# Cross attention and a routed expert layer: the place of the expert weight loads in SP's order

### Which function is being tuned?

```python
x = x + tanh(g_xattn) * attention(layernorm(x), ctx, ctx)      # Wq, Wk, Wv, Wo with biases
xt = layernorm(x).reshape(4096, 512)
probs = softmax(xt @ router_w + router_b)
gate, idx = max(probs), argmax(probs)                          # per token
e_out = xt @ expert_w[idx] + expert_b[idx]                     # expert_w: 8 x 512 x 512 f32
x = x + tanh(g_ffn) * gate * e_out
```

### What does the change do?

All eight W items now follow the last block's 3SK in SP's list, in the order W0 W1 W6 W2 W3 W4 W5 W7. W items exist only from the last block on, and items marked `^` do not exist there, so what runs behind them in that block is DR0, DR1, ~RW2 and ~RW3. W4, W5 and W7 leave the closing list. The other engines' lists stay.

```diff
 ORDER = {
     "SP": [
-        "^DC0 ~RW0 ~RW1 ^DC2 ^DC1 W0 ^DC3 ~DR2 ~DR3 ^DX0 3SQ ^DX1 3SK ^DX2 ^DX3 DR0 DR1 ^0SQ ^0SK ~RW2 W1 W6 ~RW3",
-        "^1SQ W2 ^1SK W3 ^2SQ ^2SK",
+        "^DC0 ~RW0 ~RW1 ^DC2 ^DC1 ^DC3 ~DR2 ~DR3 ^DX0 3SQ ^DX1 3SK W0 W1 W6 W2 W3 W4 W5 W7 ^DX2 ^DX3 DR0 DR1 ^0SQ",
+        "^0SK ~RW2 ~RW3 ^1SQ ^1SK ^2SQ ^2SK",
     ],
...
 CLOSING = {
     "SP": [
-        "~DR2 ~DR3 W4 W5 W7 EB ~RW0 ~RW1 ~RW2 ~RW3",
+        "~DR2 ~DR3 EB ~RW0 ~RW1 ~RW2 ~RW3",
     ],
```

### What does the profiler show before the change?

How to read it: one execution, slowest core, us unless ns; L and a number is a source line. 1 busy time by engine, 2 the same in 40 slices (tenths; PEclk the granted TensorE clock), 3 DMA queues, 4 the chain that set the end, 5 groups by cost and what they waited for, 6 DMA issues and landing times.

```text
span 1244.3 us, 18124 instructions
## 1 busy us (share of the span) xinstructions
PE 1133.0 (91%) x5656; PEld 739.5 (59%) x5656; DVE 772.9 (62%) x1652; ACT 544.5 (44%) x760; POOL 628.3 (50%) x414
## 2 busy tenths in 40 slices
PE   4598889999999999999999999999999996898895
PEld 4465446655765576557655765576557653776673
DVE  4434743685568556865686568556864665777563
ACT  3224644364436443554364436443644356322341
POOL 0014583377336733673367337733773376754552
PEclk8689889998999899999999999899999996799998
DMA  5323322333234323432333234223422328343441
GB/s 170 93 52 86 85 69 52 103 108 81 52 95 111 86 52 95 111 86 52 94 111 86 59 96 120 69 62 93 120 69 68 109 64 279 111 145 121 142 135 46
DMA packets 72844, 119.33 MB, mean 96 GB/s; under 512 B 19822, under 2 KB 20846, under 8 KB 72624
## 3 DMA queue, kind: packets, MB, share of 16 engines
q1 hardware_dynamic: 64464, 98.96, 28.8%
q0 software_dynamic: 6240, 18.68, 4.8%
q10 hardware_dynamic: 2048, 0.53, 0.2%
HBM read 50.42 MB, written 18.66 MB: 56 GB/s over the span
## 4 chain that ended last, share of the span: by engine, by line
PE 65%; DVE 19%; issue 7%; POOL 3%; ACT 2%; DMA 2%; SPq 1%; another core or an unknown queue 0%; DVEq 0%; ACTq 0%; POOLq 0%
PE jb L448 27%; PE jb L489 8%; PE hb L479 7%; PE sc L636 7%; DVE maxima L810 7%; PE sc L469 6%; POOL psum_keys L1066 2%; PE jb L577 2%; PE jb L502 2%; PE jb L562 1%; DVE xn_lo L855 1%; PE hb L624 1%; DVE rt L847 1%; PE jb L569 1%; PE jb L517 1%
## 5 line engine op out<-in xcount | busy, mean ns | idle before, releaser
L810 DVE TENSOR_REDUCE maxima<-jb 128x1 f32<-128x512 f32 x512 | 330.3, 684 | 134.6 <-PE jb L489 132.9
L1066 POOL TENSOR_TENSOR psum_keys<-psum_keys,probs 128x1024 f32<-128x1024 f32 x128 | 302.3, 2380 | 62.9 <-ACT probs L674 62.9
L674 ACT ACTIVATE probs<-sc 128x1024 f32<-128x1024 f32 x256 | 257.3, 1023 | 131.9 <-PE hb L479 55.3
L1066 POOL TENSOR_TENSOR psum_keys<-probs 128x1024 f32<-128x1024 f32 x64 | 151.1, 2380 | 292.3 <-ACT probs L674 292.3
L489 PE MATMUL jb<-k_stack,q_stack 96*128 96x512 f32 x512 | 205.5, 458 | 28.0 <-issue 6.7
L489 PEld LDWEIGHTS jb<-k_stack,q_stack 96*128 96x128 f32 x512 | 95.8, 197 | 154.0 <-DVE maxima L810 50.5
L469 PE MATMUL sc<-q_stack,k_stack 98*128 98x512 f32 x512 | 166.1, 419 | 4.8 <-ACT probs L674 3.6
L479 PE MATMUL hb<-probs,values 128*32 128x512 f32 x1024 | 140.3, 621 | 0.0
L469 PEld LDWEIGHTS sc<-q_stack,k_stack 98*128 98x128 f32 x512 | 92.5, 195 | 47.0 <-ACT probs L674 24.7
L636 PE MATMUL sc<-e_hi,heads_hi 128*128 x156 | 66.9, 429 | 5.2 <-issue 2.6
L698 ACT ACTIVATE q_hi<-jb,bias 128x512 fp32r<-128x512 f32 x32 | 22.0, 686 | 100.8 <-PE jb L448 100.8
(11 more groups left out here) (239 smaller groups left out, 2065.4 us busy)
## 6 DMA issues: line engine op xcount, KB each, us to landing
k_stack<-k_hi SPq DMA_DIRECT2D x256, 64.0 KB, 2.0
q_stack<-q_hi SPq DMA_DIRECT2D x256, 64.0 KB, 2.0
stage<-in_x SPq DMA_DIRECT2D x63, 256.0 KB, 2.9
stage<-in_ctx SPq DMA_DIRECT2D x32, 256.0 KB, 3.2
k_stack<-k_lo SPq DMA_DIRECT2D x128, 64.0 KB, 2.0
q_stack<-q_lo SPq DMA_DIRECT2D x128, 64.0 KB, 2.0
e_lo<-in_L_ffn_expert_w SPq DMA_DIRECT2D x8, 1024.0 KB, 8.5
rows<-row SPq DMA_DIRECT2D x30, 257.5 KB
```

What stands on the lines that cost most here:

```text
L674: nc.scalar.activation(probs[:, kt % 2, 2 * h2:2 * h2 + 2, :], sc[:, 2 * h2:2 * h2 + 2, :], ACT.Exp, scale=SCALE).then_inc(s["exp_done"], 1)
L810: nc.vector.tensor_reduce(maxima[g % 2][:, n:n + 1], jbs[j][:], AX.X, ALU.max).then_inc(s["mx_done"], 1)
L1066: nc.gpsimd.tensor_tensor(psum_keys[:, two, :], in0, probs[:, kt % 2, two, :], ALU.add)\
```

### How long did it take before?

| What | Value |
|---|---|
| time, median of 3 (lowest to highest) | 1246.36 us (1246.0 to 1247.05) |
| profiled execution's own time | 1246.03 us |
| its span | 1244.3 us |
| mean granted TensorE clock | 0.944 |
| busy: PE, DVE, POOL, ACT | 91%, 62%, 50%, 44% |
| chain that ended last: PE, DVE, issue, POOL | 65%, 19%, 7%, 3% |
| e_lo loads | 8 of 1024 KB, median 8.5 us from issue to landing |

### What did the forecast say?

It took GpSimd's sums of the probabilities in the last attention block as setting the pace. To the 1246.36 us of before it added 9 us for late stage tiles, other terms about nothing: 1255.4 us, between 1252.0 and 1259.0.

### Faster or slower?

Change in run time: +0.82%.

The changed kernel took 1252.37 us in the median of 42 runs (1245.19 to 1260.62), and the kernel before 1241.66 us in 42 runs beside it. The ratio is 1.0082, 95% interval 1.0066 to 1.0098: 0.82% slower, which on the 1246.36 us of before is 10.2 us (8.2 to 12.2). Single runs of one kernel spread over 15 to 17 us, so a level says less than the ratio. The profiled execution took 1257.24 us, with a span of 1255.5 us (before: 1246.03 and 1244.3) and a mean clock of 0.952.

What follows compares the result with a forecast made beforehand.

Steps and rivals of the forecast that it cites:

- The tiles would land near 1034 us: Last attention block, SP's queue: eight loads end near 1033 us, the two stage tiles (0.52 MB, 1.4 us) land near 1034.
- to get under way: Start of the eight weight loads in SP's queue: about 1.5 us allowed after their issue at 1008.65 us.
- The accumulations would start 9 us late, near 1036.7 us: Last head group: after GpSimd's two bias additions of 2.52 us, accumulations start near 1036.7 instead of 1027.77 us.
- Late maxima: Row of maxima, sent at 1020.8 us on another queue: may land late in the traffic, but hides under the 9 us.
- Little would be won back from earlier weights: First expert conversions on ScalarE: they stand behind the last group's work and found their weights landed, so little is won.
- The rest of the closing part would follow unchanged: After the accumulations: all hangs on them; traffic gone after 1045 us may give back a few tenths, clock cost as much.

### Why the prediction had the direction and the main wait right, and which step failed

The change made the kernel 0.82% slower, 10.2 us (8.2 to 12.2). The main cause is that the two x tiles for the residual of the last block are served behind 8 MB of expert weights in SP's queue: they land at 1034.0 us instead of 1012, and GpSimd, which has to add the bias to them before the last head group's sums, stands idle 10.36 us. In the profiled execution the last group's sums end 9.6 us later by it, counted from the end of the group before, and the first expert matmul follows another 2.9 us later, which the forecast did not have. Sending the same two tiles late in the kernel before, behind a router row and two of the weight loads, with the DMA engines idle while the maxima travel, made it 1.2% slower (0.8% to 1.6%, four runs), so that this alone is enough for the loss. It does not follow that early tiles restore the time: a second delay, of the maxima, stands behind it, as said below.

- **The tiles would land near 1034 us** (8.39 MB at 371 GB/s and 1.4 us for the tiles): they landed at 1034.0 us. The order in the queue held, and the rate in that stretch was 384 GB/s. That the time fits so well is partly luck: the first load was issued at 1007.11 us and not at 1008.65, and from there to the landing passed 26.9 us, not 25.5. The 1.5 us "to get under way" had no row behind it; in the changed kernel the engines moved 143 GB/s from 1009.0 to 1009.5 us and reached 348 only in the half microsecond after, some 2.4 us behind the first issue. The Trainium skill, in "DMA: Bandwidth & Descriptors", section "Queues, rings and completion order", says that each DMA engine takes the descriptors of a ring in order and goes round between queues by packets. The trace fits both: the tiles, 256 KB each and in the same queue, took 12.2 us from issue to landing, the maxima, 8 KB each and from another queue, 5.3 us.
- **The accumulations would start 9 us late, near 1036.7 us**: they started at 1036.55 instead of 1027.77 us, 8.8 us late. Counted from the end of the group before, which came 0.9 us earlier in this execution, it is 9.6 us.
- **Late maxima (the largest scores, sent on ScalarE's queue) would hide under that**: they did. The exp that the accumulations need ended at 1032.2 us (1027.7 before), while GpSimd was still waiting for the tiles. Uncovered they are not small: with the tiles sent first and all loads behind them the kernel was still 0.56% slower (0.30% to 0.82%), because TensorE waited 3.2 us for them and GpSimd then 6.15 us.
- **Little would be won back from earlier weights**: that part held. They changed none of the conversions' waits, and with the loads split around the short transfers the time was 1.0020 (0.9994 to 1.0046) of the kernel before, so no gain was seen from having them early.
- **The rest of the closing part would follow unchanged, traffic gone from after 1045 us giving back a few tenths and the clock costing as much**: this is the step that failed, a term put at about nothing. The stretch from the last accumulation to the first expert matmul became 43.1 us from 40.3, 2.9 us longer, although 3 MB had gone from it. The rows show a wait that was not there before.

The wait is for the fourth gather of token rows. In the changed kernel it is issued by GpSimd at 1074.57 us, SP sends the 2 MB load of the expert biases at 1076.18 us, and ScalarE has the gathered rows at 1083.84 us, 9.3 us after the gather's start (rows of the timelines of GpSimd, SP and ScalarE, here and below):

```profile
1074.57 2.98 POOL L1098 DMA_INDIRECT tiles_room<-rows,max_rows  x1 [0.16 <-issue]
1076.18 0.33 SPq L425 DMA_DIRECT2D eb_all<-in_L_ffn_expert_b  x1
1079.66 0.80 ACT L767 ACTIVATE tiles_room<-tiles_room 128x512 f32<-128x512 f32 x1
1083.84 0.81 ACT L767 ACTIVATE gbo<-tiles_room 128x512 f32<-128x512 f32 x1 [3.38 <-DMA tiles_room<-rows,max_rows]
1084.56 0.58 ACT L773 ACTIVATE heads_hi<-hb 128x512 fp32r<-128x512 f32 x1
```

In the kernel before, the biases went out after the gather's issue was over, and ScalarE did not wait for the transfer:

```profile
1064.37 2.83 POOL L1098 DMA_INDIRECT tiles_room<-rows,max_rows  x1 [0.16 <-issue]
1068.99 0.34 SPq L425 DMA_DIRECT2D eb_all<-in_L_ffn_expert_b  x1
1070.63 0.80 ACT L767 ACTIVATE tiles_room<-tiles_room 128x512 f32<-128x512 f32 x1
1072.27 0.81 ACT L767 ACTIVATE gbo<-tiles_room 128x512 f32<-128x512 f32 x1 [0.84 <-issue]
1072.99 0.58 ACT L773 ACTIVATE heads_hi<-hb 128x512 fp32r<-128x512 f32 x1
```

Counted from the end of the last accumulation, two shifts of 1.5 us brought the two together: the biases went out after 25.7 us instead of 27.3, and the gather after 24.1 instead of 22.6, mainly since the third gather's issue took 2.84 us instead of 0.96. The late gather alone does not explain the loss. In the kernel with the two tiles late and the loads at their old places it came after 23.9 us, the biases 2.84 us behind it instead of 1.61, the rows were in use 6.5 us after its start, and the stretch was 40.2 us:

```profile
1069.73 2.98 POOL L1098 DMA_INDIRECT tiles_room<-rows,max_rows  x1
1072.57 0.34 SPq L425 DMA_DIRECT2D eb_all<-in_L_ffn_expert_b  x1
1076.20 0.81 ACT L767 ACTIVATE gbo<-tiles_room 128x512 f32<-128x512 f32 x1 [0.58 <-DMA tiles_room<-rows,max_rows]
```

A kernel with all eight loads behind a router row shows what the changed one does: gather at 1059.29, biases at 1059.94, rows in use 8.7 us after the gather's start, ScalarE waiting 2.86 us, and also 43.1 us for the stretch. In the kernel before and in the three other orders that were run (tiles ahead of the loads, tiles late, loads split), the biases come 2.8 us or more after that gather's start and the stretch is 38.8 to 40.3 us. No run moved the biases alone, so that their load delays the gather is read from the traces and not shown by a run.

The absolute time forecast, 1255.4 us, stands 3 us above the 1252.37 measured, for another reason: beside the changed kernel the kernel before came out at 1241.66 us, not at the 1246.36 us that the sum started from. In differences the forecast was 9.0 us and the outcome 10.2 us, whose interval of 8.2 to 12.2 holds the forecast. With a term of 2.9 us missing, that closeness is in part luck.

### What carries over to other kernels?

In these runs a bulk load had two costs: its own landing, and the delay of the short transfers that came behind it in its queue or beside it in another. Before loads are moved early, list the short transfers of the next bytes-over-rate microseconds (here 8.4 MB at 380 GB/s, 22 us) with the time of their first use, and leave gaps for those that have less slack. And ask first whether anyone waits for the load: here no engine on the chain did, so there was nothing to win.

### What did the runs show of the hardware?

- A short DMA from ScalarE's queue, two rows of 8 KB, took 5.3 us instead of 1.8 us with the 16 engines full of SP's loads, in both kernels that sent it then. The tiles behind the loads in SP's own queue, 256 KB each, took 12.2 us: another queue spared most of that wait, but not the traffic.
- SP itself was held up: eight issues of 1 MB loads took 14.70 us, the first three 0.45 to 0.51 us each, the longest 5.88 us.
- Issuing a gather on GpSimd took 1.0 to 1.2 us, but 2.7 to 3.0 us when one of VectorE's weight subtractions (L832) was running as it began (1.46 us where the subtraction had 0.4 us left); it then ended 0.8 to 1.1 us after the subtraction. In the changed kernel the third gather met one, and not in the kernel before:

```profile
1070.25 2.84 POOL L1098 DMA_INDIRECT tiles_room<-rows,max_rows  x1 [0.16 <-issue]
```

```profile
1061.92 0.96 POOL L1098 DMA_INDIRECT tiles_room<-rows,max_rows  x1 [0.16 <-issue]
```

The third gather ended at 1073.09 us, 0.84 us after the end of the subtraction of 2.48 us that had begun at 1069.77 us. The Trainium skill, in "SBUF — State Buffer", section "Terms", tells of a port pair that VectorE and GpSimd share, held for a whole instruction, and the trace fits that. In the section "Who interferes with whom" of "SBUF — State Buffer" the Trainium skill infers that a `tensor_tensor` of VectorE, as this subtraction is, does not hold up the writing of DMA descriptors. The gather's 2.84 us instead of 0.96 stand against that inference.
